# A graph-attention layer with a mixture of experts: V computed by split float32r passes, its chunks dealt out between the float32 ones

## The chip, the core and the metric

The kernel runs on one core of a Trainium2 chip. Its metric is the device time of one execution, in microseconds (us), as a median over runs. Weights come from HBM by DMA. TensorE (PE in the profile; its weight loads are PEld) multiplies, VectorE (DVE), ScalarE (ACT) and GpSimd (POOL) do the rest, and SyncE (SP) issues nearly all transfers. Each engine runs its own list of instructions in order; between engines only semaphores order the work.

## The reference

The input is 96 tokens of 1024 features. The first half is a graph attention layer with 16 heads; each of its seven weight matrices is 1024x1024, float32:

```
h  = layernorm(x)
q  = h @ wq.T + bq;  k = h @ wk.T + bk;  v = h @ wv.T + bv
q2 = q @ wiq.T + biq; k2 = k @ wik.T + bik; v2 = v @ wiv.T + biv    # 16 heads of 64
scores = q2 . k2 / 8 + mask          # mask from 1536 edges: softplus(weight of the edge's type), -inf where none
x  = x + (softmax(scores) @ v2) @ wo.T + bo
```

The second half is a layer norm and eight experts of hidden size 128 (W1: 1024 to 8x128, gelu, W2: 8x128 to 1024), weighted by a softmax over the best two of eight router logits, added to x.

## The kernel before, in words

**Chunks.** Nine matrices of 4 MB are streamed in 36 chunks of 1 MB, four to a matrix. `ORDER` says which chunk has which number c. SP issues them in that order into a ring of 8 slots; chunk c waits until chunk c-8 has been used (`chunk_done`, or `lo_done` for a chunk that is split). After chunk 3 it also sends `cols` (the biases, 56 KB) and the lists of edges.

**Two ways to multiply a chunk.** A *float32 chunk* (`pair_chunk`, `quad_chunk`, by way of `strips`, L721) holds the weights still, in tiles 128x64, and lets the 96 columns of the activations move: 64 matmuls, 32 as the program counts them, each of which the trace shows as two loads and two matmuls. Its result stands with features on partitions. A *split chunk* (`split_chunk`, L779 to L781) holds 96 tokens still and lets 512 columns of weights move. Weight and activation are each cut into a high part, rounded to float32r, and the remainder; three passes per 128 rows (high x high, high x low, low x high) make 12 matmuls of 512 columns. Its result stands with tokens on partitions. The cutting is work for two engines: ACT copies the chunk to `w_hi` (`split_hi`, L381), DVE subtracts and writes `w_lo` (`split_lo`, L565). `w_hi` and `w_lo` have four slots.

Before the change the split matrices (`NATURAL`) are Wiv (chunks 20 to 23) and W2 (32 to 35). The others are float32: Wq 0 to 3, Wk 4 to 7, Wv 8 to 11, then Wiq and Wik in turn (12 to 19), Wo 24 to 27, W1 28 to 31.

**Order of PE.** It is written out by hand in the PE block. Between the chunks stand: after chunk 4 three matmuls that spread the edge keys (L818), which ACT copies out and DVE compares twelve times (`count_later`, L517) to find edges that are set twice; after chunk 5 a transpose of two biases; after chunk 9 twelve matmuls that count the mask's cells (L829); after chunk 16 the scores of heads 0 to 7, after chunk 20 those of heads 8 to 15 (`all_scores`, L838); after chunk 21 the transposes of the first probabilities (L862); after chunk 22 `attend(0)` (L872), which needs Wiv's first half (`v2n_copy(0)`) and the transposed probabilities (`probT_copy`) from ACT; after chunk 23 the other transposes; after chunk 24 `attend(1)`.

**Banks.** There are eight PSUM banks: `acc0` to `acc2` for the matrix results in turn (`GROUPS`: a group of tiles takes the next of the three, once `evacuate` on DVE has emptied it, which counts `evac`), `aux0` to `aux3`, and `stat` for the sums of the layer norm.

**Order of DVE and ACT.** These are lists written by hand too. `evacuate(g)` adds the bias to group g; for Wq it first multiplies by the layer norm's factor (L499, L500). `evacuate(0)` waits for `cols`. `softmax_exp(g)` on ACT does four heads.

## Time and profile before

| what | value |
|---|---|
| median of 3 runs | 134.76 us (133.94 to 135.93) |
| the profiled execution's own time | 134.96 us |
| its span, first to last instruction | 133.2 us |
| time beside the span | 1.76 us |
| PE busy | 119.7 us, 90% |
| DVE, ACT, POOL busy | 63.6, 38.1, 16.3 us |
| granted TensorE clock over the span | 1.00 |
| weights read | 36 chunks, 38.3 MB from HBM in all |

The profile is of one execution. Its page gives the busy time of each engine; views of the trace give single instructions with their start and duration, what ended an engine's idle time, and sums over a stretch. A float32 matmul's record lasts about 0.25 us though the next begins 0.04 us later, as matmuls are pipelined: the cost of a chunk is read from the start of its first matmul to the start of the next work.

### The profile page before, as it was taken

Reading aid. Unit: us, or ns where it says so; the run is one execution under the profiler, and the core shown is the slowest. Engines: PE = TensorE matmul, PEld = TensorE weight load, DVE = VectorE, ACT = ScalarE, POOL = GpSimd, SP = SyncE. Lnnn points to the kernel's source line nnn. Section 1 sums busy time; section 2 is a strip of 40 time slices with the busy share of each in tenths; the row PEclk is TensorE's granted clock in tenths of the full one; section 3 lists DMA queues with packets and bytes.
Section 4 is the critical chain, followed back from the end, with each engine's and each line's share of the span. In section 5 each row is a group of like instructions: output and inputs, shape, how many; then the busy total and the mean of one; then the engine's idle time right before and its main releaser. Section 6 shows DMA issues by size and latency. Waiting matters only on the chain.

```text
span 133.2 us, 4633 instructions
## 1 busy us (share of the span) xinstructions
PE 119.7 (90%) x2120; PEld 105.8 (79%) x2120; DVE 63.6 (48%) x145; ACT 38.1 (29%) x74; POOL 16.3 (12%) x46
## 2 busy tenths in 40 slices
PE   6799697999899979797989978999999999959992
PEld 2499696899798979697987655799998999827881
DVE  0542291394219721112859599301034678898031
ACT  3020000403510130000799384040001519964000
POOL 7201409940000000000000000000000160000000
PEclk9999999999999999999999999999999999999999
DMA  4999999999999999999999998844898300000012
GB/s 132 409 425 418 415 423 413 425 299 380 413 414 416 423 416 421 418 418 421 418 403 381 401 421 300 305 182 138 305 391 300 140 5 0 5 0 0 0 35 83
DMA packets 6422, 39.02 MB, mean 293 GB/s; under 512 B 1210, under 2 KB 1674, under 8 KB 1796
## 3 DMA queue, kind: packets, MB, share of 16 engines
q1 hardware_dynamic: 6100, 38.49, 73.2%
q8 instruction: 16, 0.26, 0.8%
q10 hardware_dynamic: 304, 0.25, 0.7%
q14 instruction: 2, 0.02, 0.0%
HBM read 38.34 MB, written 0.39 MB: 291 GB/s over the span
## 4 chain that ended last, share of the span: by engine, by line
issue 61%; DMA 10%; PE 9%; POOL 6%; ACT 5%; DVE 4%; POOLq 2%; SPq 2%; DVEq 0%
DMA cols_sb<-cols 10%; POOL hot L362 6%; PE aux L779 3%; PE aux L781 3%; PE aux L780 3%; ACT w_hi L381 3%; POOLq L61 2%; SPq L306 1%; ACT L447 1%; ACT q L406 1%; DVE q L500 1%; DVE xn L583 1%; DVE q L499 1%; DVE h_lo L692 0%; DVE w_lo L565 0%
## 5 line engine op out<-in xcount | busy, mean ns | idle before, releaser
L721 PE MATMUL acc<-xn,ring 128*64 128x96 f32 x512 | 22.8, 247 | 1.7 <-issue 1.7
L721 PE MATMUL acc<-k,ring 128*64 128x96 f32 x512 | 22.8, 247 | 1.4 <-issue 1.4
L721 PEld LDWEIGHTS acc<-xn,ring 128*64 128x64 f32 x512 | 21.7, 137 | 2.6 <-issue 2.5
L721 PEld LDWEIGHTS acc<-k,ring 128*64 128x64 f32 x512 | 21.7, 137 | 2.2 <-issue 2.1
L565 DVE TENSOR_TENSOR w_lo<-ring,w_hi 128x2048 fp32r<-128x2048 f32 x8 | 18.3, 2284 | 0.7 <-ACT w_hi L381 0.7
L381 ACT CAST w_hi<-ring 128x2048 fp32r<-128x2048 f32 x8 | 14.9, 1895 | 0.0
L721 PE MATMUL acc<-q,ring 128*64 128x96 f32 x256 | 11.8, 247 | 1.7 <-issue 1.7
L721 PE MATMUL acc<-xc,ring 128*64 128x96 f32 x256 | 11.4, 247 | 1.9 <-DVE q L500 1.3
L721 PEld LDWEIGHTS acc<-xc,ring 128*64 128x64 f32 x256 | 10.7, 137 | 2.6 <-issue 1.4
L721 PEld LDWEIGHTS acc<-q,ring 128*64 128x64 f32 x256 | 11.0, 137 | 2.2 <-issue 2.1
L367 POOL TENSOR_TENSOR rstd_n<-rscr_n,mhalf 96x1 f32<-96x1 f32 x1 | 2.5, 2547 | 77.8 <-DVE rscr_n L644 77.8
L390 ACT ACTIVATE prob<-prob,smax 96x96 f32<-96x96 f32 x16 | 5.8, 363 | 18.9 <-DVE smax L554 18.9
L721 PE MATMUL acc<-v,ring 128*64 128x96 f32 x224 | 10.0, 246 | 0.0
L721 PEld LDWEIGHTS acc<-v,ring 128*64 128x64 f32 x224 | 9.5, 137 | 0.1
L779 PE MATMUL aux<-w_hi,h_hi 128*96 128x256 f32 (+1 forms) x24 | 7.7, 322 | 1.5 <-DVE h_lo L692 1.5
L362 POOL TENSOR_SCALAR hot<-scratch,ecol_f,code 128x96 bf16<-128x96 f32 x12 | 8.5, 729 | 3.9 <-DVE code L510 3.9
L779 PE MATMUL acc<-w_hi,v_hi 128*96 128x512 f32 x16 | 6.6, 413 | 1.4 <-DVE w_lo L565 1.3
L781 PE MATMUL aux<-w_hi,h_lo 128*96 128x256 f32 (+1 forms) x24 | 7.6, 318 | 0.0
L780 PE MATMUL aux<-w_lo,h_hi 128*96 128x256 f32 (+1 forms) x24 | 7.6, 317 | 0.0
L502 DVE TENSOR_TENSOR k<-acc,cols_sb 128x192 f32<-128x192 f32 (+1 forms) x6 | 2.5, 424 | 8.7 <-PE acc L721 8.5
L781 PE MATMUL acc<-w_hi,v_lo 128*96 128x512 f32 x16 | 6.3, 395 | 0.0
L780 PE MATMUL acc<-w_lo,v_hi 128*96 128x512 f32 x16 | 6.3, 392 | 0.0
(153 smaller groups left out, 131.7 us busy)
## 6 DMA issues: line engine op xcount, KB each, us to landing
ring<-weights SPq DMA_DIRECT2D x36, 1024.0 KB, 10.4
x_sb<-xT SPq DMA_DIRECT2D x1, 240.0 KB, 3.1
out<-v2n_all SPq DMA_DIRECT2D x1, 192.0 KB, 2.1
out<-v2n_all SPq DMA_DIRECT2D x2, 96.0 KB, 1.7
x_sb<-xT ACTq DMA_DIRECT2D x1, 144.0 KB, 3.2
b_all<-b ACTq DMA_DIRECT2D x3, 32.0 KB
cols_sb<-cols SPq DMA_DIRECT2D x1, 56.0 KB, 12.7
ecol<-edge_cols SPq DMA_DIRECT2D x1, 18.0 KB, 12.0
```

The lines of the kernel that those rows point to most:

```text
L61: with ctx:
L306: sp.dma_start(ring[:, c % RING], weights[c]).then_inc(w_landed[c % RING], 16)
L362: last = pool.tensor_scalar(dst_hot[:, c], iota_f[:, :], ecol_f[:, 1, c:c + 1], code[:, c:c + 1], ALU.is_equal, ALU.mult)
L367: pool.tensor_tensor(rstd_n[:, 1:2], rscr_n[:, 1:2], mhalf[:, :], ALU.pow).then_inc(rstd_n_ready, 1)
L381: act.copy(w_hi[:, parts_of(c)], ring[:, c % RING]).then_inc(hi_done, 1)
L390: last = act.activation(prob[0:N, g, i], prob[0:N, g, i], ACT.Exp, bias=smax[:, g, i:i + 1], accum_out=ssum[:, g, i:i + 1])
L502: dve.tensor_tensor(to, from_, b, ALU.add).then_inc(evac, 1)
L565: dve.tensor_tensor(w_lo[:, parts_of(c)], ring[:, c % RING], w_hi[:, parts_of(c)].bitcast(F32), ALU.subtract).then_inc(lo_done, 1)
L721: last = nc.tensor.matmul(to[j:j + STRIP, first:first + N], w[:, j:j + STRIP], rhs, start=start, stop=stop)
L779: nc.tensor.matmul(out_, hi[:, kt], w_h, start=(m != W2 and kt == 0), stop=False)
L780: nc.tensor.matmul(out_, hi[:, kt], w_l, start=False, stop=False)
L781: last = nc.tensor.matmul(out_, lo[:, kt], w_h, start=False, stop=(kt == KT - 1))
```

## The change

Wv joins the split matrices. Its chunks are no longer chunks 8 to 11 in a row: they take numbers 3, 8, 12 and 16, each between float32 chunks of Wq, Wk, Wiq and Wik. They multiply the centred input (`xc`, cut into `x_hi` and `x_lo`) before the layer norm's factor is known; the factor is applied when ACT copies the result out (`value_rows`). As the result has tokens on partitions, PE transposes it back (`values_transposed`, four transposes per half), DVE adds the bias (`value_tiles`). The first such chunk is cut in two halves so that PE can start on the first. The results go to bank `stat`, as does Wiv's first half. Wo, W2 and the gates get other banks. On ACT the copies that `attend(0)` needs come before the second half of the softmax, and the cutting of chunk 23 after it.

```
-NATURAL = (WIV, W2)
+NATURAL = (WV, WIV, W2)
...
-ORDER = [(m, i) for m in (WQ, WK, WV) for i in range(CPM)]
-ORDER += [(m, i) for pair in (0, 2) for m in (WIQ, WIK) for i in (pair, pair + 1)]
+ORDER = [(WQ, 0), (WQ, 1), (WQ, 2), (WV, 0), (WQ, 3), (WK, 0), (WK, 1), (WK, 2), (WV, 1), (WK, 3)]
+ORDER += [(WIQ, 0), (WIQ, 1), (WV, 2), (WIK, 0), (WIK, 1), (WIQ, 2), (WV, 3), (WIQ, 3), (WIK, 2), (WIK, 3)]
...
-        iv_bank = (acc[1], acc[2])
-        wo_bank = (acc[0], (acc[1], acc[1], acc[2], aux[3]))
+        iv_bank = (stat, acc[2])
         w1_bank = (acc[0], acc[1])
-        w2_bank = aux[0]
-        W2_QUARTERS = ((aux[1], 0, HALF // 2), (aux[2], HALF // 2, HALF))
-        gates_bank = (aux[3], acc[2])
+        w2_bank = aux[1]
+        W2_QUARTERS = ((aux[3], 0, HALF // 2), (acc[2], HALF // 2, HALF))
+        gates_bank = (aux[0], aux[2])
...
             act.activation(sq[:, :, :], xc[:, :, :], ACT.Square).then_inc(squared, 1)
+            act.copy(x_hi[:, :, :], xc[:, :, :]).then_inc(x_hi_done, 1)
...
+            def early_split_hi(c):
+                landed(act, c)
+                act.copy(w_hi[:, parts_of(c), 0:PER], ring[:, c % RING, 0:PER]).then_inc(early_hi, 1)
+                act.copy(w_hi[:, parts_of(c), PER:], ring[:, c % RING, PER:]).then_inc(hi_done, 1)
+
+            def value_rows(h):
+                act.wait_ge(chunk_done, last_chunk_of(WV, h) + 1)
+                act.activation(cut(nat, h), stat[0:N, :], ACT.Copy, scale=rstd_n[:, 0:1]).then_inc(v_nat, 1)
...
             value_hi(0)
-            value_hi(1)
+            split_hi(12)
+            split_hi(16)
+            value_rows(1)
             softmax_exp(0)
             softmax_exp(1)
-            for c in range(20, 24):
-                split_hi(c)
+            value_hi(1)
+            split_hi(20)
+            split_hi(21)
+            split_hi(22)
             softmax_exp(2)
+            probT_copy(0)
+            probT_copy(1)
             v2n_copy(0)
             softmax_exp(3)
-            probT_copy(0)
-            probT_copy(1)
-            v2n_copy(1)
+            split_hi(23)
             probT_copy(2)
             probT_copy(3)
+            v2n_copy(1)
...
+            def value_tiles(i):
+                dve.wait_ge(vT_done, i + 1)
+                dve.tensor_tensor(quad(v, i), tiles(aux[3], KG), column(bias[:, 4, KG * i:KG * (i + 1)], KG), ALU.add)\
+                    .then_inc(v_ready, 1)
...
             evacuate(0)
+            early_split_lo(3)
+            evacuate(1)
             for i in range(2):
                 dve.tensor_tensor(quad(xn, i), quad(xc, i), of_token(rstd[:, 0], KG), ALU.mult).then_inc(xn_ready, 1)
-            evacuate(1)
             evacuate(2)
             edge_codes()
             evacuate(3)
             count_later()
+            one_hot_sources()
             evacuate(4)
-            one_hot_sources()
-            evacuate(5)
+            split_lo(8)
...
             pair_chunk(2, xc)
-            pair_chunk(3, xc)
+            pe.wait_ge(x_lo_done, 1)
+            pe.wait_ge(evac, 1)
+            split_chunk(3, x_hi, x_lo, stat)
+            pair_chunk(4, xc)
...
+            def values_transposed(h):
+                pe.wait_ge(v_nat, h + 1)
+                for t in range(KG):
+                    kt = KG * h + t
+                    last = nc.tensor.transpose(aux[3][:, N * t:N * (t + 1)], nat[:, P * kt:P * (kt + 1)], ident[0:N, 0:N])
+                last.then_inc(vT_done, 1)
```

How the change moves instructions, engine by engine. First PE, from the end of chunk 2 to the middle of chunk 9. A row of `L721` (in the changed kernel `L771`) is 32 matmuls to a chunk; L818 (L876) are the edge keys; L834 to L836 are the three passes of a split chunk, of which each split chunk has four sets in a row. Before:

```order
L721 MATMUL stat<-rdiag,ones 64x96 x2
L721 MATMUL acc<-xc,ring 64x96 x64
L721 MATMUL acc<-xn,ring 64x96 x32
L818 MATMUL aux<-b_all,key_w 128x512 x3
L721 MATMUL acc<-xn,ring 64x96 x32
L822 MATMUL aux<-ident,late_rows 128x16
L721 MATMUL acc<-xn,ring 64x96 x128
```

and of the change (the "..." stand for three more sets of L834 to L836):

```order
L771 MATMUL stat<-rdiag,ones 64x96 x2
L771 MATMUL acc<-xc,ring 64x96 x32
L834 MATMUL stat<-w_hi,h_hi 96x512
L835 MATMUL stat<-w_lo,h_hi 96x512
L836 MATMUL stat<-w_hi,h_lo 96x512
...
L771 MATMUL acc<-xc,ring 64x96 x32
L771 MATMUL acc<-xn,ring 64x96 x32
L876 MATMUL aux<-b_all,key_w 128x512 x3
L771 MATMUL acc<-xn,ring 64x96 x64
L881 MATMUL aux<-ident,late_rows 128x16
```

Behind that last row the change has chunk 8, the second split chunk. The edge keys moved from behind the fifth chunk (number 4) to behind the sixth (number 5), and two of the float32 chunks of this stretch became split ones.

Second DVE, from the fourth evacuation of Wq to the evacuations of Wk. L517 (L547) are the twelve comparisons, L525 (L555) the one-hot rows of the edges' sources, L502 (L532) evacuations of Wk, L596 the lower part of a split chunk. Before:

```order
L511 SCALAR_TENSOR_TENSOR key_col<-ecol_f 128x12
L499 TENSOR_TENSOR q<-acc,rstd 128x192
L500 TENSOR_TENSOR q<-q,cols_sb 128x192
L517 SCALAR_TENSOR_TENSOR k,dup<-prob,key_col,scratch 128x128 x12
L502 TENSOR_TENSOR k<-acc,cols_sb 128x384
L524 SCALAR_TENSOR_TENSOR dup<-dup,ecol_f 128x12
L525 TENSOR_TENSOR k<-scratch,dup 128x1152
L502 TENSOR_TENSOR k<-acc,cols_sb 128x384
L593 COPY late_cols<-aux 128x16
```

and of the change:

```order
L541 SCALAR_TENSOR_TENSOR key_col<-ecol_f 128x12
L529 TENSOR_TENSOR q<-acc,rstd 128x192
L530 TENSOR_TENSOR q<-q,cols_sb 128x192
L547 SCALAR_TENSOR_TENSOR k,dup<-prob,key_col,scratch 128x128 x12
L554 SCALAR_TENSOR_TENSOR dup<-dup,ecol_f 128x12
L555 TENSOR_TENSOR k<-scratch,dup 128x1152
L532 TENSOR_TENSOR k<-acc,cols_sb 128x384
L596 TENSOR_TENSOR w_lo<-ring,w_hi 128x2048
L638 COPY late_cols<-aux 128x16
```

The lower part of chunk 8 now stands behind the comparisons, the one-hot rows and one evacuation.

Third ACT, around the heads. L381 (L393) makes the higher part of a split chunk, L390 (L411) are the exponentials, four to a group, L396 (L417) the transposed probabilities, L400 (L421) Wiv's result. Before:

```order
L381 CAST w_hi<-ring 128x2048 x4
L390 ACTIVATE prob,ssum<-prob,smax 96x96 x4
L400 COPY v2n_all<-acc 96x512
L390 ACTIVATE prob,ssum<-prob,smax 96x96 x4
L396 COPY probT<-aux 96x384 x2
L400 COPY v2n_all<-acc 96x512
```

and of the change:

```order
L393 CAST w_hi<-ring 128x2048 x3
L411 ACTIVATE prob,ssum<-prob,smax 96x96 x4
L417 COPY probT<-aux 96x384 x2
L421 COPY v2n_all<-stat 96x512
L411 ACTIVATE prob,ssum<-prob,smax 96x96 x4
L393 CAST w_hi<-ring 128x2048
```

The higher part of chunk 23 moved from ahead of both groups of exponentials to behind them and behind the three copies.

## Rows read from the trace of the kernel before

**Rows 1.** The page: span, and PE's busy time, share of the span and instructions.
```profile
span 133.2 us, 4633 instructions
PE 119.7 (90%) x2120; PEld 105.8 (79%) x2120; DVE 63.6 (48%) x145; ACT 38.1 (29%) x74; POOL 16.3 (12%) x46
```

**Rows 2.** Sums over a stretch: start:end, length, busy time by engine, clock, DMA share, GB/s.
```profile
16.82:71.68 54.86, 49.94 (x1120) 47.52 (x1121) 25.61 (x80) 14.29 (x30) 8.54 (x12) 1.00 1.01 406
```

**Rows 3.** Instructions in order of time, PE: start, duration, line, operation, shape, count.
```profile
16.82 2.86 PE L721 MATMUL acc<-xc,ring 128*64 128x96 f32 x64 [1.26 <-DVE q L500]
19.49 2.80 PE L721 MATMUL acc<-xn,ring 128*64 128x96 f32 x63
...
71.68 0.45 PE L779 MATMUL acc<-w_hi,v_hi 128*96 128x512 f32 x1
...
74.62 0.92 PE L838 MATMUL aux<-k,q 64*96 64x96 f32 x16
75.47 0.47 PE L779 MATMUL acc<-w_hi,v_hi 128*96 128x512 f32 x1
...
78.32 0.82 PE L862 MATMUL aux<-ident,prob 96*96 96x96 f32 x8
```

**Rows 4.** PE in order of time, then a line of the waits and a DMA queue.
```profile
41.64 3.69 PE L721 MATMUL acc<-xn,ring 128*64 128x96 f32 x84 [0.31 <-issue]
...
47.94 3.69 PE L721 MATMUL acc<-q,ring 128*64 128x96 f32 x84 [0.80 <-issue]
...
PE acc L721 <- issue: 4.8, 7, 0.9
...
q8 instruction: 16, 0.26, 0.8%
```

**Rows 5.** In order of time, DVE and PE, 15.9 to 31 us; last a group of the page.
```profile
15.93 0.36 DVE L499 TENSOR_TENSOR q<-acc,rstd 128x192 f32<-128x192 f32 x1 [2.71 <-DMA cols_sb<-cols]
16.32 0.36 DVE L500 TENSOR_TENSOR q<-q,cols_sb 128x192 f32<-128x192 f32 x1
...
23.32 0.82 PE L818 MATMUL aux<-b_all,key_w 2*128 2x512 bf16 x3
...
25.34 0.35 DVE L517 SCALAR_TENSOR_TENSOR k<-prob,key_col,scratch 128x128 bf16<-128x128 f32 x1 [4.80 <-ACT prob L415]
...
28.76 0.56 DVE L502 TENSOR_TENSOR k<-acc,cols_sb 128x384 f32<-128x384 f32 x1
29.43 1.36 DVE L525 TENSOR_TENSOR k<-scratch,dup 128x1152 bf16<-128x1152 f32 x1
...
L565 DVE TENSOR_TENSOR w_lo<-ring,w_hi 128x2048 fp32r<-128x2048 f32 x8 | 18.3, 2284 | 0.7 <-ACT w_hi L381 0.7
```

**Rows 6.** In order of time, DVE, PE and ACT around the heads; last a group.
```profile
75.58 0.55 DVE L549 SCALAR_TENSOR_TENSOR prob<-aux,mask 96x384 f32<-96x384 f32 x1 [1.41 <-PE aux L838]
...
78.08 2.28 DVE L565 TENSOR_TENSOR w_lo<-ring,w_hi 128x2048 fp32r<-128x2048 f32 x1
...
80.41 0.47 PE L779 MATMUL acc<-w_hi,v_hi 128*96 128x512 f32 x1 [1.27 <-DVE w_lo L565]
...
84.18 0.48 PE L779 MATMUL acc<-w_hi,v_hi 128*96 128x512 f32 x1
...
76.96 0.38 ACT L390 ACTIVATE prob<-prob,smax 96x96 f32<-96x96 f32 x1 [2.58 <-DVE smax L554]
...
78.52 0.58 ACT L400 COPY v2n_all<-acc 96x512 f32<-96x512 f32 x1
79.00 0.37 ACT L390 ACTIVATE prob<-prob,smax 96x96 f32<-96x96 f32 x1
...
80.44 0.83 ACT L396 COPY probT<-aux 96x384 f32<-96x384 f32 x2
...
L381 ACT CAST w_hi<-ring 128x2048 fp32r<-128x2048 f32 x8 | 14.9, 1895 | 0.0
```

**Rows 7.** PE in order of time: its first matmuls.
```profile
1.24 2.74 PE L786 MATMUL acc<-b_all 128*128 128x512 bf16 x6 [1.24 <-DVE b_all L468]
```

More of the change, by code:

```diff
@@ L188, in gnn_ffn_kernel @@
         lo_done = sem("lo_done")
+        early_hi = sem("early_hi")
+        early_lo = sem("early_lo")
+        x_hi_done = sem("x_hi_done")
+        x_lo_done = sem("x_lo_done")
+        v_nat = sem("v_nat")
+        vT_done = sem("vT_done")
+        v_ready = sem("v_ready")
+        cells_out = sem("cells_out")
         part_ready = sem("part_ready")
@@ L418, in _ @@
                     .then_inc(b2_landed, 16)
+            split_hi(8)
+            act.wait_ge(rstd_n_ready, 1)
+            value_rows(0)
             act.wait_ge(tw_landed, 16)
@@ L566, in split_lo, with early_split_lo @@
                                   ALU.subtract).then_inc(lo_done, 1)
+            def early_split_lo(c):
+                for made, done, part_ in ((early_hi, early_lo, slice(0, PER)), (hi_done, lo_done, slice(PER, KG))):
+                    dve.wait_ge(made, (EARLY if made is early_hi else SPLIT).index(c) + 1)
+                    dve.tensor_tensor(w_lo[:, parts_of(c), part_], ring[:, c % RING, part_],
+                                      w_hi[:, parts_of(c), part_].bitcast(F32), ALU.subtract).then_inc(done, 1)
+            def value_tiles(i):
+                dve.wait_ge(vT_done, i + 1)
+                dve.tensor_tensor(quad(v, i), tiles(aux[3], KG), column(bias[:, 4, KG * i:KG * (i + 1)], KG), ALU.add)\
+                    .then_inc(v_ready, 1)
             def value_lo(i):
@@ L601, in _ @@
                                      ALU.mult, ALU.add).then_inc(b2_split, 1)
+            evacuate(6)
+            value_lo(0)
+            split_lo(12)
             build_mask()
             evacuate(7)
-            value_lo(1)
-            for g in range(8, 12):
-                evacuate(g)
-            evacuate(12)
+            evacuate(8)
+            evacuate(9)
+            split_lo(16)
+            evacuate(10)
             scores(0)
             scores(1)
-            evacuate(13)
+            evacuate(11)
+            value_tiles(1)
+            value_lo(1)
             normalise(0)
             normalise(1)
-            evacuate(14)
+            evacuate(12)
             split_lo(20)
-            evacuate(15)
+            evacuate(13)
             split_lo(21)
@@ L777, in split_chunk @@
                     kt = KG * kg + i
+                    if c in EARLY and i == PER:
+                        pe.wait_ge(lo_done, SPLIT.index(c) + 1)
                     w_h, w_l = w_hi[:, parts_of(c), i, first:end], w_lo[:, parts_of(c), i, first:end]
@@ L819, in _ @@
                                  start=True, stop=True).then_inc(keys_done, 1)
-            group_chunk(5, xn, ready_normed)
+            group_chunk(6, xn, ready_normed)
+            group_chunk(7, xn)
             pe.wait_ge(late_landed, 32)
             nc.tensor.transpose(aux[3][:, 0:2 * KT], late_rows[:, :], ident[0:2 * KT, 0:2 * KT]).then_inc(late_done, 1)
-            for c in range(6, 10):
-                group_chunk(c, xn)
+            split_chunk(8, x_hi, x_lo, stat)
+            group_chunk(9, xn)
+            def values_transposed(h):
[4 more added lines that the diff above has]
+                last.then_inc(vT_done, 1)
             pe.wait_ge(late_out, 1)
+            values_transposed(0)
+            pair_chunk(10, q)
+            pe.wait_ge(v_ready, 1)
             pe.wait_ge(src_ready, 1)
@@ L932, in _ @@
             for kt in range(KT):
-                last = nc.tensor.matmul(aux[3][0:N, 0:EXPERTS], x1c[:, kt], wr[:, kt], start=(kt == 0), stop=(kt == KT - 1))
+                last = nc.tensor.matmul(aux[0][0:N, 0:EXPERTS], x1c[:, kt], wr[:, kt], start=(kt == 0), stop=(kt == KT - 1))
             last.then_inc(logits_done, 1)
```

56 lines of the change are left out of this document (33 added, 23 removed).

## The prediction, as it was put on record before the changed kernel had run

> **What bounds the kernel now.** I read the page first: PE is busy for 119.7 of 133.2 us [rows 1], so an edit counts by what it does to PE's line. The sums by stretch come next: from the start of chunk 3 to the start of Wiv (16.82 to 71.68 us) PE is busy for 49.94 of 54.86 us at full clock, while DVE works for 25.6 us and ACT for 14.3 us, so both have room on average [rows 2]. Then PE's instructions in order of time. A float32 chunk takes 2.67 us, from 16.82 to 19.49 us; a split chunk takes 2.94 us where its first load is exposed and 2.85 us where it isn't, so 2.9 us [rows 3]. A split chunk is therefore the slower by 0.23 us: as arithmetic the change gains nothing.
>
> What it can gain are PE's idle times that nothing in the trace releases. There are seven such waits in float32 chunks [rows 4]. They return regularly: one ends at 41.64 us, the next at 47.94 us, 6.30 us later, where two float32 chunks alone would need 5.34 us. So each costs 0.96 us of PE's line, more than the idle time printed beside it, as a matmul's record outlasts its turn; seven cost **6.7 us**. The queue named "instruction" moved 16 packets [rows 4] for 4240 PE instructions [rows 1], 265 to a packet, and a float32 chunk has 128 (64 loads, 64 matmuls). I read the wait as one block of instructions that arrives late, about every two float32 chunks. A split chunk has 24 instructions in 2.9 us, so it uses up a block far more slowly.
>
> The page "Runtime: NRT & Kernel Launch" of the Trainium skill (section "Instruction fetch mechanics") says that instructions come in blocks of 256, fetched while the block before is executed, and that this is mostly hidden. The trace agrees on the size and differs on the hiding, with 0.96 us a block here; by the page alone the change has nothing to win, and that is the third rival below.
>
> **The change part by part**, from chunk 3 on; durations from rows, each against the profiled execution's 134.96 us. That is 0.2 us above the median shown (134.76).
>
> 1. *Chunk 3 as a split chunk* still waits for DVE's first evacuation, which waits for the biases until 15.93 us and ends at 16.68 us [rows 5]; now the first half of its lower part comes behind it. A whole one takes 2.28 us [rows 5], a half 1.14 us. PE starts 0.14 us after its releaser, as now (16.68 to 16.82), so at 17.9 us: **+1.1 us**. The second half is ready 1.1 us later, when PE still has the first half's six passes (1.45 us) to do. The cutting of the input on ACT and DVE falls into DVE's 2.71 us of waiting for the biases and costs nothing; were that cover gone, 0.9 us for DVE's pass (2.28 us x 768/2048). Bounds 0.9 to 1.4.
> 2. *Four split chunks for four float32 ones:* 4 x 0.23 = **+0.9 us**. Bounds 0.7 to 1.1 from the two durations.
> 3. *Eight transposes of V.* Eight of a similar shape took 0.82 us [rows 3]: **+0.8 us**. What surrounds them hides: ACT copies the result out (0.58 us for the same shape [rows 6]) while PE does the next float32 chunk.
> 4. *Chunk 8 waits for its lower part.* Now PE: chunk 3 ends at 20.8 us, chunks 4 and 5 at 26.1 us, and the edge keys start there; they take 0.8 us [rows 5], chunks 6 and 7 5.34 us, the small transpose some 0.2 us, and PE is ready for chunk 8 at 32.4 us. DVE can't serve it then. Its comparisons started 2.02 us after the keys and were over 5.44 us after them (25.34 and 28.76 against 23.32 us [rows 5]); behind them come, in another order than before, an evacuation and the one-hot rows, together 2.03 us (28.76 to 29.43 + 1.36), and only then the lower part, 2.28 us [rows 5]. That ends 5.44 + 2.03 + 2.28 = 9.75 us after the keys began, and PE starts at 36.0 us: a new wait of **+3.6 us**. ACT isn't late: its higher part (1.9 us [rows 6]) follows the copies of the keys, which end at about the comparisons' start, so it is done some 4 us after the keys began. Bounds: 2.6 us, if a late block holds PE meanwhile, to 4.0 us. Queued behind that wait are all PE's later work and, by the ring, chunk 16's transfer, which has time.
> 5. *The late blocks.* Of the seven, **-6.7 us**. New ones arise where float32 chunks stand three in a row with no long wait: in 13 to 15 and in 17 to 19. I take one each, 2 x 0.96 = **+1.9 us**; at the second DVE's list, with chunk 20's lower part at its end, comes out about as late, which makes it no cheaper. The others fall into split chunks or the wait of step 4. Bounds: none (0) to four (3.8 us); chunks 3 to 19 hold 13 x 128 + 4 x 24 instructions and some 80 others, seven blocks, of which three are surely covered.
> 6. *Chunks 12 and 16* need their lower parts too. From the end of chunk 10 DVE has an evacuation like the 0.36 us ones [rows 5], one of V's lower parts, 0.4 us (2.28 us x 384/2048), and chunk 12's, 2.28 us: 3.1 us with 0.14 us to hand over, 3.2 us. PE has the mask's twelve small matmuls, some 0.7 us, and chunk 11: 3.4 us. For chunk 16 it is 0.36 + 2.28 us against chunk 15's 2.67 us and a late block. Taken as 0; bounds 0 and 0.5.
> 7. *Around the heads.* Count from T, when DVE starts on the second scores (75.58 us now [rows 6]). Chunk 22 waits for the lower part that follows them, as before: 1.27 us at T+4.8, unchanged. Chunk 23 started at T+8.6. ACT now goes: four exponentials from T+1.38 to T+2.94; the transposed probabilities can be copied once PE has made them (chunk 21 over at T+2.74, four transposes 0.41 us [rows 3]), T+3.2; two copies 0.83 us and Wiv's half 0.48 us bring T+4.6; four more exponentials 1.44 us, T+6.05; only then chunk 23's higher part, 1.9 us, T+7.95 [rows 6]. DVE's lower part ends at T+10.2, PE starts at T+10.4 instead of T+8.6: **+1.8 us**. Before, that higher part was made ahead of the exponentials. Bounds 1.3 to 2.2. `attend(0)`, for which the copies were moved, had no wait: chunk 22's 80.41 us, 2.9 us for it and 0.85 us as for the scores (74.62 to 75.47) make 84.16 us, where chunk 23 began. Moving them gains nothing.
> 8. *Other banks* for Wo, W2 and the gates keep each wait where it was; from chunk 24 on the order on each engine is the same. Bounds: -0.3 to +0.3.
>
> Sum: 1.1 + 0.9 + 0.8 + 3.6 - 6.7 + 1.9 + 1.8 = +3.4 us, so 134.96 + 3.4 = **138.4 us**, 2.7% above the median shown. Of this 1.6 us has arisen by the start of Wiv, and 1.8 us inside it. With the bounds of steps 4 and 5 at opposite ends the likeliest case spans 137.0 to 139.8 us.
>
> **The rivals.**
>
> *The blocks get ahead (not slower).* If the queue can fetch on during the 3.6 us at chunk 8 and in every split chunk, the stalls of step 5 in 13 to 15 and 17 to 19 are gone as well: 138.4 - 1.9 = 136.5 us, 1.3% above the median, within what can be told from no change. It decides if one split chunk in four gives more lead than three float32 chunks lose. For it: four chunks in that order hold 408 instructions in 10.9 us, 6.8 us to a block of 256, above the 6.30 us that a block takes now [rows 4]. Against it: the waits of now return at even distances, so no lead was ever kept past a block. Chance 0.20.
>
> *The clock falls during the new wait.* The trace has no PE idle time of 3.6 us; the clock is at 2.4 GHz throughout the stretch [rows 2]. At the kernel's start six matmuls of 512 columns took 2.74 us [rows 7], 0.46 us each against 0.24 us a pass in Wiv [rows 3]: that is the lower level, 1.2 GHz. If it returns for as long as that, PE loses 1.4 us, and 2.8 us for twice as long: 139.8 to 141.2 us. Chance 0.10. The page "TensorE: Matmul & The Clock Gate" of the Trainium skill (section "HAM oscillation") says that idle gaps can bring the lower clock back; no run here shows it.
>
> *The idle times are not blocks of instructions* but return with time, say with the transfers that run all through [rows 2]. Then all but the one under step 4's wait stay: 134.96 + 1.1 + 0.9 + 0.8 + 3.6 - 1.0 + 1.8 = 142.2 us. Against it: the distances of two float32 chunks, and the packets' number. Chance 0.08. This is what follows from the rule of the "Runtime" page above.
>
> *That the change doesn't do what it says* can be left out: the passes, the transposes and the order stand in PE's list.
>
> **How the numbers follow.** The likeliest case has 0.62, the rivals 0.20, 0.10 and 0.08. The predicted time is 138.4 us. A difference under 2% (2.7 us: below 132.1 or above 137.5 us) can hardly be told from none with this kernel, whose three runs lie 1.5% apart. The likeliest case lies above 137.5 us four times in five, as do the second and third rivals nearly always; the first lies inside, one time in eight below if step 4 is also at its lower bound. Slower 0.67, same 0.30, faster 0.03. The range leaves out the lowest of the first rival and the third one's upper end: 135.8 to 141.2 us.
>
> **What would show it.** Right: PE's first pass of chunk 3 at 17.9 us; an idle time of 3 to 4 us ahead of chunk 8's first pass, released by DVE's lower part; one of about 1.8 us ahead of chunk 23, released by the same line; one or two waits on nothing between chunks 9 and 20 instead of seven; the clock at 1.00. Wrong: chunk 8 starting right behind the small transpose, seven waits on nothing or none, idle times on DVE's lower parts of chunks 12 or 16, or a stretch from chunk 24 to the end that is over 0.5 us longer or shorter than now.

## The result, and the profile after

The changed kernel takes **140.59 us** (median of 4 runs, 138.88 to 140.62), the kernel before in the same sitting 134.71 us (133.94 to 135.93). The ratio is 1.040, 95% interval 1.029 to 1.051: slower. (Ratios here leave disturbed executions out; medians and ranges are of all of them.) The profiled execution of the changed kernel took 138.88 us, the shortest of the four. It is compared with the profiled one of before, 134.96 us: 3.92 us more, 4.0 us more in span.

The page of the changed kernel (span, busy times, the clock in 40 slices, the queue of instruction blocks):

```profile
span 137.2 us, 4252 instructions
...
PE 122.7 (89%) x1920; PEld 103.8 (76%) x1920; DVE 73.1 (53%) x151; ACT 47.6 (35%) x82; POOL 16.2 (12%) x46
...
PEclk9999999999779999999999999999999999999999
...
q8 instruction: 15, 0.25, 0.7%
```

PE has 200 instructions fewer than in [rows 1] and is busy for 3.0 us more. Part of that is a clock that the kernel before did not show in its profile: two slices at 7.

Sums over four stretches of the changed kernel (columns as in [rows 2]): from chunk 3 to chunk 20, a piece of it inside chunk 8, from chunk 20 to chunk 24, from there to the end:

```profile
17.60:73.98 56.38, 52.74 (x920) 45.49 (x921) 33.09 (x84) 21.09 (x35) 8.40 (x12) 0.97 0.99 394
36.30:39.60 3.30, 3.30 (x10) 2.11 (x9) 0.37 (x1) 0.00 (x0) 0.00 (x0) 0.50 1.00 412
73.98:91.74 17.76, 14.94 (x96) 10.37 (x96) 11.09 (x15) 7.21 (x22) 0.00 (x0) 1.00 0.81 309
91.74:137.20 45.46, 41.40 (x683) 37.35 (x682) 21.40 (x39) 14.44 (x22) 2.55 (x1) 1.00 0.30 107
```

The last two stretches in the kernel before:

```profile
71.68:87.80 16.12, 14.85 (x96) 10.35 (x97) 11.17 (x15) 7.56 (x23) 0.00 (x0) 1.00 0.95 367
87.80:133.20 45.40, 41.42 (x683) 37.36 (x682) 21.41 (x39) 14.10 (x22) 2.55 (x1) 1.00 0.30 105
```

The 4.0 us are therefore: 0.78 at the start of chunk 3 (17.60 against 16.82 us [rows 3]), 1.52 from there to chunk 20 (56.38 against 54.86 us [rows 2]), 1.64 from chunk 20 to 24, 0.06 behind it.

PE of the changed kernel in order of time (start, duration, work, count, idle time ahead and what ended it):

```profile
17.60 0.45 PE L834 MATMUL stat<-w_hi,h_hi 128*96 128x512 f32 x1 [2.43 <-DVE w_lo L602]
...
20.50 2.86 PE L771 MATMUL acc<-xc,ring 128*64 128x96 f32 x64
...
25.93 0.82 PE L876 MATMUL aux<-b_all,key_w 2*128 2x512 bf16 x3
26.68 4.83 PE L771 MATMUL acc<-xn,ring 128*64 128x96 f32 x110
31.98 0.98 PE L771 MATMUL acc<-xn,ring 128*64 128x96 f32 x18 [0.46 <-issue]
32.89 0.23 PE L881 MATMUL aux<-ident,late_rows 16*128 16x16 f32 x1
35.64 0.47 PE L834 MATMUL stat<-w_hi,h_hi 128*96 128x512 f32 x1 [2.52 <-DVE w_lo L596]
...
36.90 0.63 PE L835 MATMUL stat<-w_lo,h_hi 128*96 128x512 f32 x1
...
40.15 2.86 PE L771 MATMUL acc<-xn,ring 128*64 128x96 f32 x64
42.94 0.55 PE L889 MATMUL aux<-ident,v2n_all 96*128 96x96 f32 x4
43.42 2.86 PE L771 MATMUL acc<-q,ring 128*64 128x96 f32 x64
...
49.67 0.47 PE L834 MATMUL stat<-w_hi,h_hi 128*96 128x512 f32 x1
...
52.62 5.50 PE L771 MATMUL acc<-k,ring 128*64 128x96 f32 x128
...
60.77 0.47 PE L834 MATMUL stat<-w_hi,h_hi 128*96 128x512 f32 x1
...
67.84 5.50 PE L771 MATMUL acc<-k,ring 128*64 128x96 f32 x128
73.98 0.45 PE L834 MATMUL stat<-w_hi,v_hi 128*96 128x512 f32 x1 [0.64 <-DVE w_lo L596]
...
82.71 0.47 PE L834 MATMUL acc<-w_hi,v_hi 128*96 128x512 f32 x1 [1.25 <-DVE w_lo L596]
...
88.12 0.47 PE L834 MATMUL acc<-w_hi,v_hi 128*96 128x512 f32 x1 [1.57 <-DVE w_lo L596]
```

Three things are to be seen. Chunk 8 waits 2.52 us for DVE's lower part and then runs at half clock: 4.51 us (35.64 to 40.15) where chunk 12 takes 2.95 us (49.67 to 52.62), so 1.56 us more. Behind chunk 8 no float32 chunk is interrupted: the rows from 52.62 and 67.84 us are whole, x128. Chunk 23 waits 1.57 us.

PE's waits, by line and releaser (total, times, longest), where the kernel before had seven times "issue", 4.8 us [rows 4]:

```profile
PE stat L834 <- DVE w_lo L596: 3.2, 2, 2.5
PE acc L834 <- DVE w_lo L596: 2.8, 2, 1.6
PE stat L834 <- DVE w_lo L602: 2.4, 1, 2.4
...
PE acc L771 <- issue: 0.5, 1, 0.5
```

The waits on nothing, but for one of 0.46 us in chunk 7, have become waits on lower parts (L596, L602).

That the seven waits of the kernel before are blocks of instructions, which the prediction argued from averages, its trace shows directly, as it holds each packet of the queue "instruction" with its times. Each wait stands 255 to 257 recorded PE instructions (loads and matmuls) behind the one before it, but for one step of 511. Each ends 1.27 to 1.58 us after a packet of 16 KB has landed, which took 1.0 to 1.1 us: one ran from 20.72 to 21.82 us, and the wait ended at 23.09 us; one from 39.10 to 40.12 us, and the wait ended at 41.64 us. These packets started only 3.6 to 3.9 us after PE had entered the block before, so that a block took 6.1 to 6.4 us, where PE needs 5.3 to 5.4 us for two float32 chunks. In the changed kernel the blocks that PE entered between 44.62 and 71.78 us had landed 2.7 to 7.3 us earlier.

Why chunk 8's is late stands in DVE's rows, in order of time:

```profile
31.56 1.36 DVE L555 TENSOR_TENSOR k<-scratch,dup 128x1152 bf16<-128x1152 f32 x1
32.84 0.55 DVE L532 TENSOR_TENSOR k<-acc,cols_sb 128x384 f32<-128x384 f32 x1
33.31 2.28 DVE L596 TENSOR_TENSOR w_lo<-ring,w_hi 128x2048 fp32r<-128x2048 f32 x1
```

DVE has no idle time there. The lower part starts when its turn comes, behind the one-hot rows and an evacuation.

### The profile page after: what moved, and what is told of

It is laid out like the page before. It is cut to its first block, busy times and chain, and to the rows that moved or that the text cites. A ratio compares the mean times of both kernels' runs of the same rounds, so it can differ in the third digit from the quotient of the medians.

```text
span 137.2 us, 4252 instructions
## 1 busy us (share of the span) xinstructions
PE 122.7 (89%) x1920; PEld 103.8 (76%) x1920; DVE 73.1 (53%) x151; ACT 47.6 (35%) x82; POOL 16.2 (12%) x46
## 4 chain that ended last, share of the span: by engine, by line
issue 61%; DMA 9%; PE 8%; POOL 6%; ACT 5%; DVE 5%; POOLq 2%; SPq 1%
DMA ring<-weights 9%; POOL hot L373 6%; ACT w_hi L393 3%; PE aux L834 2%; PE aux L836 2%; PE aux L835 2%; POOLq L63 2%; DVE w_lo L602 2%; ACT L477 1%; SPq L317 1%; ACT q L427 1%; ACT w_hi L397 1%; PE acc L836 1%; PE acc L834 1%; PE acc L835 1%
## 5 line engine op out<-in xcount | busy, mean ns | idle before, releaser
L596 DVE TENSOR_TENSOR w_lo<-ring,w_hi 128x2048 fp32r<-128x2048 f32 x11 | 25.1, 2284 | 1.7 <-ACT w_hi L393 1.7
L771 PE MATMUL acc<-k,ring 128*64 128x96 f32 x512 | 22.3, 247 | 0.0
L771 PEld LDWEIGHTS acc<-k,ring 128*64 128x64 f32 x512 | 21.4, 137 | 1.0 <-issue 0.8
L393 ACT CAST w_hi<-ring 128x2048 fp32r<-128x2048 f32 x11 | 20.7, 1897 | 4.1 <-DMA ring<-weights 4.0
L771 PEld LDWEIGHTS acc<-xn,ring 128*64 128x64 f32 x256 | 10.8, 137 | 1.5 <-issue 1.5
L771 PE MATMUL acc<-xn,ring 128*64 128x96 f32 x256 | 11.5, 247 | 0.5 <-issue 0.5
L834 PE MATMUL stat<-w_hi,h_hi 128*96 128x512 f32 x16 | 7.3, 455 | 5.0 <-DVE w_lo L596 2.5
L771 PEld LDWEIGHTS acc<-xc,ring 128*64 128x64 f32 x256 | 10.7, 137 | 1.2 <-DMA ring<-weights 0.8
L771 PE MATMUL acc<-xc,ring 128*64 128x96 f32 x256 | 11.4, 247 | 0.2 <-DMA ring<-weights 0.2
L771 PE MATMUL acc<-q,ring 128*64 128x96 f32 x256 | 11.4, 247 | 0.0
L771 PEld LDWEIGHTS acc<-q,ring 128*64 128x64 f32 x256 | 10.7, 137 | 0.3
L771 PE MATMUL acc<-v,ring 128*64 128x96 f32 x192 | 8.5, 246 | 0.0
L532 DVE TENSOR_TENSOR k<-acc,cols_sb 128x192 f32<-128x192 f32 (+1 forms) x6 | 2.5, 420 | 11.0 <-PE acc L771 11.0
L771 PEld LDWEIGHTS acc<-v,ring 128*64 128x64 f32 x192 | 8.1, 137 | 0.1
L834 PEld LDWEIGHTS stat<-w_hi,h_hi 128*96 128x96 f32 x16 | 2.8, 175 | 6.5 <-issue 2.9
L411 ACT ACTIVATE prob<-prob,smax 96x96 f32<-96x96 f32 x16 | 5.8, 365 | 4.7 <-DVE smax L585 4.7
L836 PE MATMUL stat<-w_hi,h_lo 128*96 128x512 f32 x16 | 6.9, 430 | 0.0
L835 PE MATMUL stat<-w_lo,h_hi 128*96 128x512 f32 x16 | 6.9, 429 | 0.0
L834 PE MATMUL aux<-w_hi,h_hi 128*96 128x512 f32 (+1 forms) x16 | 5.5, 341 | 1.5 <-DVE h_lo L742 1.5
```

Of the source, the lines that this page charges most:

```text
L393: act.copy(w_hi[:, parts_of(c)], ring[:, c % RING]).then_inc(hi_done, 1)
L411: last = act.activation(prob[0:N, g, i], prob[0:N, g, i], ACT.Exp, bias=smax[:, g, i:i + 1], accum_out=ssum[:, g, i:i + 1])
L532: dve.tensor_tensor(to, from_, b, ALU.add).then_inc(evac, 1)
L596: dve.tensor_tensor(w_lo[:, parts_of(c)], ring[:, c % RING], w_hi[:, parts_of(c)].bitcast(F32), ALU.subtract).then_inc(lo_done, 1)
L771: last = nc.tensor.matmul(to[j:j + STRIP, first:first + N], w[:, j:j + STRIP], rhs, start=start, stop=stop)
L834: nc.tensor.matmul(out_, hi[:, kt], w_h, start=(m != W2 and kt == 0), stop=False)
```

## Experiments

The theory after the first look: two lists that were written in an unlucky order (DVE's at chunk 8, ACT's at chunk 23) cost 2.6 and 1.6 us, and the first also costs the clock. The rival: these are only where PE happens to wait, and without them the same time is lost elsewhere, because what bounds the stretch is DVE, the transfers or the blocks.

**e1_lo8: chunk 8's lower part ahead of the comparisons.**

```
             evacuate(3)
+            split_lo(8)
             count_later()
             one_hot_sources()
             evacuate(4)
-            split_lo(8)
```

> The changed kernel with one edit: on DVE the lower part of chunk 8 stands ahead of the twelve comparisons instead of behind the one-hot rows. Theory (the order of DVE's list makes PE wait 2.5 us ahead of chunk 8, and that wait lets PE's clock fall): the lower part ends 6.4 us after the edge keys, when PE arrives, so the wait goes (-2.5 us) and with it the stretch at half clock (-1.6 us where it is one, -3.3 us where the mean clock is 0.975): 134.5 to 136.5 us, clock 1.00 over the whole span. Rival (the split passes themselves, with 96 columns held still, lower the clock): the wait goes but the clock stays at 0.975 to 0.988, 138 us.

Measured: 137.15 us (136.42 to 138.76), 1.013 of before (1.005 to 1.022). PE of this kernel in order of time, and a sum over the stretch behind its first wait:

```profile
17.62 0.71 PE L834 MATMUL stat<-w_hi,h_hi 128*96 128x512 f32 x1 [2.42 <-DVE w_lo L602]
...
33.88 0.47 PE L834 MATMUL stat<-w_hi,h_hi 128*96 128x512 f32 x1
...
17.60:21.00 3.40, 3.38 (x8) 2.33 (x9) 3.30 (x8) 0.00 (x0) 0.00 (x0) 0.51 1.02 422
```

The wait ahead of chunk 8 is gone (33.88 us has no idle time), so the order on DVE was its cause, and 3.4 us of the median went with it (2.5 us from 138.88 to 136.42 us, between the executions with one fall of the clock). The clock did not follow: it now fell at chunk 3, behind an idle time of 2.42 us that the changed kernel had as well (2.43 us) without losing its clock there in the profile, and once more at the start of W2, behind 1.47 us.

**e2_hi23: chunk 23's higher part right behind chunk 22's, and no longer behind the exponentials.**

```
             split_hi(22)
+            split_hi(23)
             softmax_exp(2)
...
             softmax_exp(3)
-            split_hi(23)
```

> The changed kernel with one edit: on ACT the higher part of chunk 23 comes right after chunk 22's, ahead of the third and fourth softmax groups. Theory (it is only its place behind the exponentials that delays chunk 23): the idle time of 1.57 us ahead of chunk 23 goes, and -1.6 us, 139.0 us against 140.6. Rival (the third softmax group now comes later on ACT, and attend(0) or DVE's lower part of chunk 22 waits in its place): no gain, 140.6 us, with an idle time of like size ahead of L942 or of chunk 22.

Measured: 138.64 us (137.71 to 141.90), 1.024 of before (1.014 to 1.034). The first passes of chunks 8 and 23, and the clock in 40 slices:

```profile
PEclk9999977999999999999999999999999999999999
...
37.24 0.47 PE L834 MATMUL stat<-w_hi,h_hi 128*96 128x512 f32 x1 [2.83 <-DVE w_lo L596]
...
87.07 0.47 PE L834 MATMUL acc<-w_hi,v_hi 128*96 128x512 f32 x1 [0.43 <-DVE w_lo L596]
```

Chunk 23's wait fell from 1.57 to 0.43 us, and 1.95 us of the median went. Of this 1.1 us is the wait (137.71 and 137.85 us against 138.88 us, all with one fall of the clock); the rest is that fewer executions had two falls. The profile also shows that the fall is not bound to chunk 8: here that chunk waited 2.83 us and then ran at full clock (37.24 to 40.20 us), and the fall stood at chunk 3.

**e3_both: both edits.**

> The changed kernel with both edits: the lower part of chunk 8 ahead of the comparisons, the higher part of chunk 23 ahead of the softmax groups. Theory: the gains add, -2.5 -1.6 to -3.3 -1.6 us: 133.0 to 135.0 us, so the change is then worth 0 to 1.7 us against the kernel before; the seven late blocks of instructions (6.7 us) are nearly all gone and what is left of their gain shows here. Rival: the late blocks come back where the long wait no longer gives the fetch time to get ahead (one each in chunks 13 to 15 and 17 to 19, 0.96 us each): 135 to 137 us.

Measured: 135.61 us (134.76 to 136.20), 1.003 of before (0.996 to 1.011). Two moved calls bring the changed kernel back to the time of before, 5.0 us in the median; some 3.6 us of it (135.3 us on average against 138.88 us) is left between executions with one fall of the clock, and the rest is one fall fewer in the median execution. From chunk 3 to chunk 20 it needs 52.49 us (17.84 to 70.33), 2.4 us less than the kernel before, and it pays that back in the later start, chunk 23 and, in the median execution, the clock (0.987 in three of four). One block is still late, in chunk 7:

```profile
32.42 0.98 PE L771 MATMUL acc<-xn,ring 128*64 128x96 f32 x18 [0.33 <-issue]
```

**e4_fill: the changed kernel with ten more matmuls ahead of chunk 8**, whose result is not used, so that PE is busy for most of the wait and only the clock should change.

```
+            pe.wait_ge(evac, 4)
+            for i in range(10):
+                nc.tensor.matmul(acc[0][:, 0:P], ident[:, :], ident[:, :], start=True, stop=True)
```

> The changed kernel with ten added float32 matmuls of 128 columns (their result is overwritten) between the small transpose and chunk 8, where PE otherwise idles; 0.21 us each, so 2.1 of the 2.5 us are filled and chunk 8 starts when it did. Theory (idling lets the clock fall): the clock stays at 1.00, chunk 8 takes 2.9 instead of 4.5 us, 137.0 to 137.5 us against 138.9 (clock 0.988) and 140.6 us (clock 0.975). Rival (the clock falls for another reason, split passes or power): clock 0.975 to 0.988 and 140 us as before.

Measured: 140.53 us (139.19 to 140.75), 1.038 of before: nothing won. Its trace, PE in order of time and a sum over the stretch behind the wait of chunk 3:

```profile
34.12 2.50 PE L884 MATMUL acc<-ident 128*128 128x128 f32 x20
37.31 0.47 PE L834 MATMUL stat<-w_hi,h_hi 128*96 128x512 f32 x1 [0.69 <-DVE w_lo L596]
...
40.27 2.86 PE L771 MATMUL acc<-xn,ring 128*64 128x96 f32 x64
...
17.80:21.20 3.40, 3.40 (x9) 2.19 (x10) 3.30 (x9) 0.00 (x0) 0.00 (x0) 0.50 1.02 424
```

Chunk 8 now ran at full clock (2.96 us, 37.31 to 40.27). That doesn't show the fill to be the reason, as it did so in e2 without one. The clock fell at chunk 3, and a second time at the start of W2 (two slices of its page, 8 and 7 tenths), where PE had waited 1.47 us. The fall isn't bound to one wait: there are three idle times of 1.5 to 2.5 us behind which it has been seen, and filling one leaves two. All three stand ahead of split passes, so that these four runs do not tell the idle time from the kind of work behind it.

**e5_fill3: e3 with such a fill ahead of chunk 3.**

> The kernel of the third experiment (both edits; 135.6 us, mean clock 0.987 or 0.973) with ten added float32 matmuls of 128 columns ahead of chunk 3, where PE idles for 2.5 us; their result is overwritten. Each step of 0.012 to 0.013 in the mean clock goes with about 1.7 us. Theory (a stretch at half clock follows one of PE's idle times, and any of three can bring it: ahead of chunk 3, ahead of chunk 8, and of 1.5 us ahead of W2): chunk 3 brings none any more, the one ahead of W2 can still come, so the mean clock is 0.987 or 1.00, never under, and the time 134 to 135.6 us. Rival (the lower clock doesn't go by idle times): as often 0.973 as before, 135.6 to 136.2 us.

Measured: 134.48 us (133.57 to 135.76, 10 runs), 0.996 of before (0.990 to 1.001). The mean clock was 1.00 in five of ten executions (133.57 to 133.98 us) and 0.985 to 0.987 in the others (134.97 to 135.76 us), where e3 had 0.973 to 0.987 in all four. One fall goes with some 1.7 us. On e5's chip e7 and e8 below, which have both edits and no fill, kept the full clock in 3 of 19 executions, so the fill makes falls rarer. Which fall it takes away isn't shown: in the profiles of e3, e7 and e8 the fall stood at W2 and not at chunk 3.

**e6_lead4: what makes a block late?** The seven late blocks of before can be the price of so many float32 instructions, or the block can be waiting behind the 1 MB transfers that SP issues ahead. In the kernel before, chunks 4 to 19 are issued only when chunk c-4 is done, so that at most four are under way.

```
+                if 4 <= c < 20:
+                    sp.wait_ge(chunk_done, c - 4 + 1)
                 sp.dma_start(ring[:, c % RING], weights[c])
```

> The kernel before with one edit in SP's list: for chunks 4 to 19 it issues chunk c only when chunk c-4 is done, so at most some three chunks' packets wait in the queue, where it was up to seven. Theory (a block of instructions comes late because it queues behind the weights' packets): the waits on nothing in chunks 4 to 19 shrink or go, up to -6.7 us: 128.5 to 132 us. Rival (the block is late whatever else is in the queues, or the waits have another cause): seven waits of about 0.96 us as now, 134 to 136 us. A third way: PE waits for weights, which a lead of four chunks no longer covers, slower than 136 us.

Measured: 133.31 us (131.37 to 134.87), 0.980 of before (0.972 to 0.988): faster than both kernels. Its waits on nothing, and where the longest stood:

```profile
63.90 4.51 PE L723 MATMUL acc<-k,ring 128*64 128x96 f32 x104 [1.33 <-issue]
...
PE acc L723 <- issue: 2.8, 3, 1.3
```

Three instead of seven. The longest is in chunk 18, after the limit had ended and chunks 20 to 23 had gone out together (when chunk 15 was done); but one of 0.90 us, in chunk 14 (51.53 us), came while the limit held.

**e9_lead4all: the same for chunks 4 to 23.**

> The kernel before with SP's chunks 4 to 23 issued only when the chunk four before is done (in the sixth experiment: chunks 4 to 19, after which chunks 20 to 23 went out together and two late blocks came back, 0.9 and 1.3 us). Theory (late blocks queue behind the weights): those two go as well, up to -2 us against the sixth experiment; 130 to 132.5 us, where Wiv's lower parts on DVE now hold PE instead by some 1 us. Rival (the two have another cause): 133 us as in the sixth.

Measured: 133.20 us (132.16 to 134.72, 6 runs) against 134.52 us, ratio 0.985 (0.978 to 0.992). PE in order of time, the sum from chunk 3 to chunk 20, the waits, and the page's line on the transfers (the last column is the median time from issue to landing, us):

```profile
26.48 10.78 PE L723 MATMUL acc<-xn,ring 128*64 128x96 f32 x256
...
45.43 3.69 PE L723 MATMUL acc<-q,ring 128*64 128x96 f32 x84 [0.25 <-issue]
...
68.64 0.45 PE L781 MATMUL acc<-w_hi,v_hi 128*96 128x512 f32 x1 [2.69 <-DVE w_lo L567]
...
16.55:68.64 52.09, 48.62 (x1120) 46.91 (x1121) 25.89 (x80) 13.53 (x29) 8.64 (x12) 1.00 0.98 371
...
PE acc L723 <- issue: 0.8, 2, 0.5
...
ring<-weights SPq DMA_DIRECT2D x36, 1024.0 KB, 7.1
```

The same 1120 matmuls in the same order as in [rows 2], four chunks in one piece (x256), two short waits on nothing (0.54 and 0.25 us) instead of seven. Without its new wait of 2.69 us the stretch is 49.40 us, 5.46 us under before. So the late blocks are not a property of the instructions alone: with fewer weight transfers ahead their packets start sooner, here 2.1 to 3.8 us after PE has entered the block before, where it was 3.6 to 3.9 us. They do not always vanish. The profile of e10 below, with the same limit and the same instructions in this stretch, has four waits on nothing, 2.2 us (packets 1.4 to 4.3 us after PE had entered the block before), and without its wait on a lower part its stretch is 51.45 us, 3.4 us under before. The page "Runtime: NRT & Kernel Launch" of the Trainium skill (section "Instruction fetch mechanics") says that crossing into the next block is mostly hidden. This trace nearly agrees (0.8 us); that of the kernel before does not (4.8 us of idle time [rows 4]), and the number of transfers under way is what differs.

**e7_together: is dealing them out needed?** e3 with the split chunks of V as numbers 3, 8, 12 and 13, so that six float32 chunks follow with no split chunk between them.

```
-... (WV, 2), (WIK, 0), (WIK, 1), (WIQ, 2), (WV, 3), (WIQ, 3), (WIK, 2), (WIK, 3)]
+... (WV, 2), (WV, 3), (WIK, 0), (WIK, 1), (WIQ, 2), (WIQ, 3), (WIK, 2), (WIK, 3)]
```

> The kernel of the third experiment with V's last two chunks one behind the other (numbers 12 and 13) instead of dealt out (12 and 16), so that six float32 chunks follow in a row. Theory (float32 chunks use up a block of instructions faster than it is replaced, a split chunk in between makes up for it): one or two waits on nothing of up to 0.96 us each come back in those six chunks, +1 to +2 us by the start of Wiv's first chunk. Rival (dealing out is not what removed the waits, only the smaller number of instructions): no wait on nothing in those six, no change by the start of Wiv.

Measured: 134.57 us (133.36 to 135.20, 10 runs), 0.998 of before (0.994 to 1.001). No wait on nothing at all:

```profile
51.02 5.50 PE L771 MATMUL acc<-k,ring 128*64 128x96 f32 x128
...
63.22 5.50 PE L771 MATMUL acc<-k,ring 128*64 128x96 f32 x128
```

Dealing the last two out gains nothing that can be told (1.003 of before in e3, with an interval that overlaps). This also limits what e9 shows: here the transfers take 12.6 us from issue to landing, longer than in e9, and no block is late. The instruction queue's packets show why: with 24 passes in 5.7 us PE uses up a block so slowly on the two split chunks that the block which it enters at 55.87 us had landed 5.76 us before. The next two, at 61.48 and 67.15 us, had landed 1.95 and 1.45 us before. So the six float32 chunks eat up the lead that the split chunks had given, and the last block came no earlier than those that were late in the kernel before (1.27 to 1.58 us). Whether a seventh or eighth would have waited was not run.

**e8_lead5: both remedies.** e3 with chunks 5 to 19 held until chunk c-5 is done.

> The kernel of the third experiment with SP's chunks 5 to 19 issued only when the chunk five before is done. Theory (the queue's depth makes blocks late): the one wait left in the third experiment (0.7 us in chunk 7) goes, the rest is unchanged: -0.7 us. Rival: no change, 135.6 us. If the higher parts of chunks 12 or 16 now wait for their weights, +1 us or more ahead of those chunks.

Measured: 135.58 us (134.60 to 136.34, 9 runs), 1.006 of before (1.002 to 1.010). No gain over e3. The late block in chunk 7 stayed (0.74 us of idle time), and chunk 16 got a new wait of 0.62 us for its lower part. So the two do not add up here. That the split chunks had taken away what the limit could have taken fits this, but isn't shown: this limit allows five transfers, e9's four.

**e10_lead_tail: e9 with six such fill matmuls ahead of W2.**

> The ninth experiment's kernel with six added float32 matmuls of 128 columns (result unused) ahead of W2, where PE idles for 1.5 us. Theory (an idle time there can bring a stretch at half clock, about 1.7 us): runs with a mean clock of 0.987 get rarer, the median falls by up to 1.7 us. Rival (the clock falls there for the low activity of the small matmuls before it, or anyway): as often as in the ninth, the same time.

Measured: 134.12 us (131.41 to 137.12, 6 runs) against 134.52 us. Too scattered for a verdict: the mean clock was still below 0.99 in three of six. It settles nothing on the clock. What its profile adds is the four waits on nothing named at e9: the longest are 0.61 us (in chunk 16) and 0.78 us (in chunk 18), with the limit in force.

**e11_best_change: e7 with both fills.**

> The changed kernel with its new idle times taken away: both edits of the third experiment, V's last two chunks together (seventh), fills ahead of chunk 3 (fifth) and ahead of W2. Theory: at clock 1.00 it takes 133.4 us as the seventh did there, and the clock falls in few runs: 133.0 to 134.0 us, 0.5 to 1.3% faster than the kernel before; so the change had about 1.5 us to give. Rival: clock 0.987 in most runs as in the seventh, 134.5 us.

Measured: 133.57 us (133.10 to 134.19; one execution took 694.27 us and is left out), 0.990 of before (0.984 to 0.996), the clock at 0.998 or more in all of them. The split passes can be had at a small gain once the two orders are mended and PE's idle times are filled. The limit of e9 is about as good (0.985, with an interval that overlaps) and much simpler.

**e12_lead45: e9 with chunks 20 to 23 held only until chunk c-5 is done.**

> The kernel before, with transfers of chunks 4 to 19 held until chunk c-4 is done and of chunks 20 to 23 until chunk c-5 is done. With c-4 for all (e9) PE had one new wait, 2.69 us ahead of chunk 20, released by DVE's lower part, since chunk 20 was sent only when chunk 16 was over (57.8 us). Theory (instructions queue behind the weights' packets, and each chunk needs its transfer plus 4.2 us of cutting): chunk 20 is sent one float32 chunk and the scores earlier, 3.5 us, its lower part is early, the wait goes wholly, and the late blocks stay at 1 us or less in all: 133.2 - 2.7 = 130.5 us, 0.97 of before. Rival (what helped in e9 was only that the queue was almost empty): with a fifth chunk in the queue the late blocks come back between chunks 15 and 19, up to two of 0.9 us: 132.3 us.

Measured: 134.21 us (131.63 to 136.09, 6 runs) against 135.34 us, too scattered for an interval. PE in order of time:

```profile
62.49 4.51 PE L724 MATMUL acc<-k,ring 128*64 128x96 f32 x104 [1.06 <-issue]
...
67.86 0.44 PE L782 MATMUL acc<-w_hi,v_hi 128*96 128x512 f32 x1 [0.85 <-DVE w_lo L568]
```

The wait ahead of chunk 20 fell from 2.69 to 0.85 us, and a block was late by 1.06 us in chunk 18, where e9 had none. That the fifth chunk brought it back isn't shown, as e10 has 0.78 us at the same place with four. The sum from chunk 3 to chunk 20 is 51.3 us instead of 52.1 in e9.

## Why the prediction was right or wrong

The forecast of slower than before by over 2% came true; the time was 140.59 us where 138.4 us was given, inside the range. The agreement of the profiled execution (138.88 us) is in part luck: the late blocks that were forecast and did not come (1.9 us) are made up for by a fall of the clock that the likeliest case put at nothing (1.56 us). Without that fall the execution would have taken 137.3 us, 1.9% above before, so that even "slower by over 2%" came by way of a rival. Three of the prediction's own signs of being right failed: the wait ahead of chunk 8 was 2.52 us and not 3 to 4, the clock was not at 1.00, and there were no waits on nothing between chunks 9 and 20, which it had named as a sign of being wrong. One of its sums is off, though nothing hangs on it: with the bounds of steps 4 and 5 at opposite ends the case spans 136.9 to 139.3 us, not 137.0 to 139.8.

| step | predicted, us | in the profile after, us | |
|---|---|---|---|
| 1 chunk 3 later | +1.1 | +0.78 (17.60 against 16.82): 1.3 for the lower part, less 0.55 as the biases landed earlier | mechanism held, size under the lower bound of 0.9 |
| 2 split for float32 | +0.9 | 0.2 a chunk, as from [rows 3] | held |
| 3 transposes | +0.8 | +0.96 (42.94 to 43.42, twice) | held |
| 4 chunk 8 waits | +3.6 | +2.6, and 0.8 of a late block just before | mechanism held, size at the lower bound |
| 5 late blocks gone | -6.7 | about -5.9, as a remainder | over-sized |
| 5 late blocks left | +1.9 | 0; 0.64 of a wait at chunk 20 in their place | **failed** |
| 6 chunks 12, 16 | 0 | 0 | held |
| 7 chunk 23 waits | +1.8 | +1.64 | held |
| 8 banks | 0 | +0.06 | held |
| rival: the clock falls | chance 0.10 | +1.56 in the profile, two such falls in the other runs | **came true** |

*Step 4.* DVE's list did what was read from the order. From the keys (25.93 us) to PE's start (35.64 us) are 9.71 us, where the working gave 9.9. What it left out of the forecast, and had as its lower bound, is that PE would come later: a block was late in chunk 7 (31.98 us), and the two chunks from 26.68 to 32.89 us took 6.21 us against 5.43 us for the two from 20.50 us. Removing the cause (e1) brought 3.4 us.

*Step 5, what goes.* All seven waits of [rows 4] went, but seven blocks were not worth 6.7 us. In e9, with the same chunks in the same order, 5.46 us went and two short waits stayed. In the changed kernel the terms from chunk 3 to chunk 20 are the splits 0.8, transposes 0.96, wait 2.6, late block 0.8, clock 1.56 and chunk 20's wait with its handover 0.7: 7.4 us in all, with +1.52 us measured, so 5.9 us went, as the remainder of a sum. Read one by one in the kernel before, the seven gaps in PE's line are 0.5 to 1.1 us each, 6.3 us together, 0.9 us on average where 0.96 was taken. I had taken a block's own time from the shortest chunk, 2.67 us; chunks behind another kind of work take 2.79 us (40.15 to 42.94).

*Step 5, what was left.* This is the step that failed. No block was late in chunks 13 to 15 or 17 to 19: the first rival's point, that blocks get ahead, held from chunk 8 on. I had argued that no lead is ever kept past a block, from the even distances in the kernel before. There the lead never had a chance: each block took 6.1 to 6.4 us to come and 5.3 to 5.4 us to use. A split chunk makes a block last longer than its successor needs to come, and the lead that arises is kept: at its next five blocks behind chunk 8 the changed kernel had it at 2.7 to 7.3 us. e7 shows it being spent, from 5.76 to 1.45 us over six float32 chunks. So three float32 chunks in a row were too few to make a block late; I had counted the chunks and not the lead that they started with. e6 and e9 add that the time a block takes to come is no constant either: it was shorter for most blocks when fewer transfers were ahead.

*The clock.* The second rival, to which I gave 0.10, came true together with the first rival's point. The row 36.30:39.60 shows 0.50, which is 1.2 GHz, behind 2.52 us of idle PE. Its price was predicted as 1.4 us and is 1.56. One such stretch lowers the mean over 137.2 us by 0.012, so the profiled execution's 0.988 is one and the 0.975 of the three others two; they took 140.6 us, 1.7 us more. That is the difference between the profiled execution and the median. The page "TensorE: Matmul & The Clock Gate" of the Trainium skill (section "HAM oscillation") says that idle gaps can bring the lower clock back; the profile after agrees, with 1.56 us at chunk 8 behind 2.52 us of idle time, though e2's 2.83 us at the same place brought no fall. I had argued from the fact that the kernel before shows no fall in its profile. In the executions of it that stand beside the experiments the mean clock was 0.975 to 0.987 in 20 of 53, which one profile could not show.

The third rival (idle times that return with time) fell: the waits on nothing behind chunk 8 are gone.

What stays open: why one idle time is followed by a fall in one execution and not in another (chunk 3 lost its clock behind 2.42 to 2.52 us in e1, e2 and e4, not behind 2.43 us in the changed kernel's profile or 2.56 us in e3's), whether the split passes behind it have a part in that, and why the same limit left 0.8 us of late blocks in one profile and 2.2 us in another.

## What to carry to other kernels

A pass that needs prepared operands moves the bound to the list of the engine that prepares them: read that list at each place, since moving two calls brought back 5.0 of the 5.9 us by which this change fell behind, 3.6 us of them without the clock. Waits on nothing that return after the same number of instructions can be blocks of instructions behind one's own transfers; compare them with the packets of the instruction queue. Limiting how many transfers are under way (two lines, 0.985 of before) won about as much as the rewritten arithmetic with all its remedies (0.990). Add to every new idle time of PE of 1.5 to 2.5 us the chance of a half-clock stretch, here 1.6 us each.

## What the runs showed of the hardware

In the kernel before, each late block of instructions began 1.27 to 1.58 us after a packet of 16 KB had landed on the instruction queue, and the packet started 3.6 to 3.9 us after the block before it had begun. With at most four 1 MB transfers ahead the idle time from late blocks fell from 4.8 us to 0.8 us in one profile (e9) and 2.2 us in another (e10). Split chunks, which use up a block slowly, gave the next ones a lead of 5.76 us that six float32 chunks took down to 1.45 us (e7, with transfers 12.6 us from issue to landing).

The clock's fall moves: it stood at chunk 8 in the changed kernel's profile, at chunk 3 in those of e1, e2 and e4, and at the start of W2 in those of e1, e3, e4 and e7. Each of these falls came in split passes behind 1.47 to 2.52 us of idle PE; 2.83 us ahead of chunk 8 in e2 and 2.69 us ahead of chunk 20 in e9 brought none. With the wait at chunk 8 gone, executions at full clock were 3 of 19 (e7 and e8), with chunk 3's wait filled as well five of ten (e5), and with W2's filled too five of five beside the one of 694 us (e11, 0.998 or more).
